# A decoder layer with self-attention, retention and experts: another order of matmuls, expert blocks and weighted sums, and a weighted sum by token with a column of ones

**Profiler page.** One profiled execution on the slowest core, in us unless ns is written; L12 is line 12 of the kernel. 1 busy time (PEld: TensorE's weight loads), 2 busy tenths in 40 slices (PEclk: granted clock), 3 DMA queues, 4 the chain that ended last, 5 costly groups with the idle time before them and its releaser, 6 DMA issues.

```text
span 1130.0 us, 24209 instructions
## 1 busy us (share of the span) xinstructions
PE 903.5 (80%) x9104; PEld 555.3 (49%) x9104; DVE 741.5 (66%) x1706; ACT 459.6 (41%) x1059; POOL 402.2 (36%) x374
## 2 busy tenths in 40 slices
PE   4566657888888887888888887888888887889876
PEld 2334344555555554555555554555555554545443
DVE  1546475849677775949676785959677785946443
ACT  2334344344444444444434344454444354442211
POOL 3234434334344424334344334334344334322100
PEclk9967789999999999999999999999999999989899
DMA  5010007080613416080624417080623407070752
GB/s 164 1 29 2 28 24 157 2 180 1 144 45 90 98 43 145 9 179 0 138 50 92 96 33 155 9 179 0 139 49 84 104 25 154 9 151 13 150 120 60
DMA packets 59474, 89.01 MB, mean 79 GB/s; under 512 B 3376, under 2 KB 22064, under 8 KB 59184
## 3 DMA queue, kind: packets, MB, share of 16 engines
q1 hardware_dynamic: 59440, 88.54, 35.4%
HBM read 83.28 MB, written 5.24 MB: 78 GB/s over the span
## 4 chain that ended last, share of the span: by engine, by line
PE 39%; DVE 33%; issue 9%; ACT 7%; POOL 6%; DMA 3%; DVEq 1%; SPq 1%; POOLq 0%; ACTq 0%
PE expert_sum L321 10%; DVE probs L759 8%; DVE hidden L693 5%; PE third L291 5%; DVE simT L767 5%; PE four L479 3%; PE four L404 3%; ACT x_tok L546 2%; PE four L417 2%; DVE stats L676 2%; PE hid L313 2%; DVE row_max L763 2%; DVE shift L685 2%; PE third L471 2%; POOL q2T L865 2%
## 5 line engine op out<-in xcount | busy, mean ns | idle before, releaser
L321 PE MATMUL expert_sum<-hidden,vals_sb 128*128 128x512 f32 x512 | 274.0, 617 | 81.0 <-DVE hidden L693 81.0
L693 DVE SCALAR_TENSOR_TENSOR hidden<-hid,gate_bc 128x512 f32<-128x512 f32 x256 | 174.7, 684 | 134.8 <-PE hid L315 119.5
L876 POOL TENSOR_TENSOR probs<-probs,row_max 128x512 f32<-128x512 f32 x128 | 133.6, 1044 | 333.4 <-DVE row_max L763 333.4
L597 ACT ACTIVATE probs<-probs 128x512 f32<-128x512 f32 x128 | 80.7, 631 | 281.2 <-POOL probs L876 281.2
L313 PE MATMUL hid<-x2T_hi,keys_hi 128*128 128x512 f32 x256 | 151.5, 592 | 25.4 <-POOL x2T_lo L851 25.4
L759 DVE TENSOR_TENSOR probs<-four,const 128x512 f32<-128x512 f32 x128 | 87.7, 685 | 112.9 <-PE four L417 92.3
L321 PEld LDWEIGHTS expert_sum<-hidden,vals_sb 128*128 128x128 f32 x512 | 90.1, 189 | 133.8 <-DVE hidden L693 117.0
L479 PE MATMUL four<-const,probs 128*128 128x128 f32 x512 | 84.3, 313 | 35.5 <-DVE simT L767 19.8
L479 PEld LDWEIGHTS four<-const,probs 128*128 128x128 f32 x512 | 70.6, 163 | 74.5 <-ACT probs L597 28.9
L315 PE MATMUL hid<-x2T_hi,keys_lo 128*128 128x512 f32 x256 | 101.4, 396 | 0.0
L314 PE MATMUL hid<-x2T_lo,keys_hi 128*128 128x512 f32 x256 | 101.0, 395 | 0.0
(11 more groups left out here) (113 smaller groups left out, 1409.5 us busy)
## 6 DMA issues: line engine op xcount, KB each, us to landing
gate_bc<-gate_rows SPq DMA_DIRECT2D x32, 1024.0 KB, 16.1
gate_bc<-gate_rows SPq DMA_DIRECT2D x64, 256.0 KB, 4.6
gate_bc<-gate_rows SPq DMA_DIRECT2D x32, 512.0 KB, 8.5
xT<-in_x_T SPq DMA_DIRECT2D x16, 256.0 KB, 10.6
cT<-in_ctx_T SPq DMA_DIRECT2D x16, 256.0 KB, 8.1
x_tok<-in_x SPq DMA_DIRECT2D x16, 256.0 KB, 8.4
out<-out_tok SPq DMA_DIRECT2D x16, 256.0 KB, 2.3
gate_bc<-in_keys_T SPq DMA_DIRECT2D x1, 1024.0 KB, 10.1
```

What stands on the lines that cost most here:

```text
L321: mm(Y[:, :], vals_sb[:, k, :], hidden[k % 2][:, :], start=(k == 0), stop=(k == BLOCKS - 1)).then_inc(pe_y, 1)
L693: v.scalar_tensor_tensor(out=hidden[k % 2][:, :], in0=HB[k % 2][:, :], scalar=0.0, in1=gate_bc[:, k, :], op0=ALU.max, op1=ALU.mult).then_i ...
L876: gp.tensor_tensor(s, s, top, ALU.subtract).then_inc(shifted, 1)
```

**Old kernel.**

| | before |
|---|---|
| median of 3 runs | 1132.32 us (1131.61 to 1133.88) |
| profiled execution, its time | 1131.78 us |
| its span | 1130.0 us |
| TensorE matmul busy | 903.5 us, 80% of the span |
| VectorE busy | 741.5 us, 66% |
| ScalarE busy | 459.6 us, 41% |
| GpSimd busy | 402.2 us, 36% |
| mean granted TensorE clock | 0.956 of 2.4 GHz |

**Task.**

```python
x = _layernorm(x + attn(x))              # 16 heads of 8, causal softmax
x = _layernorm(x + retention(x, ctx))    # queries from x, keys and values from ctx
x = _layernorm(x + experts(x))           # 32 experts of 64, best 4 gates per token
# attn
scores = jnp.where(causal, jnp.einsum('bhqk,bhsk->bhqs', q, k) * scale, -jnp.inf)
attn_out = jnp.einsum('bhqs,bhsk->bhqk', jax.nn.softmax(scores, axis=-1), v)
# retention
sim = jnp.einsum('bhnd,bhsd->bhns', _xpos(q), _xpos(k)) * _decay_mask(L, H)[None]
ret = jnp.einsum('bhns,bhsd->bhnd', sim, v)      # then normalised by head, gated, projected
# experts
gates = jax.nn.sigmoid(xt @ expert_sel.T)        # all but the best 4 of a token set to 0
scores = jax.nn.relu(jnp.einsum('nd,edf->nef', xt, keys)) * gate_full[:, :, None]
out = jnp.einsum('nef,efv->nv', scores, values)
```

**Patch.** The order on all engines is new. In pair `p`, TensorE first does the scores, and the weighted sums of pair `p-1` come just ahead of the transposes of pair `p`; before, the sums of pair `p` ended pair `p`. A block's matmul into the sum comes two blocks behind its hidden features, not one, with four buffers `hidden` where there were two, and `simT` is doubled. The joint part and the small matmuls are put in another order; two of the gates' steps (1 + e and its inverse) go from VectorE to ScalarE as a logarithm and an exponential. GpSimd waits for `shift` before it starts `k2T`.

In the self-attention the transposed weights are now the stationary operand (128x64), and the values are the moving one, 18 columns for two heads: 8 of a head and a column of ones each. The result is by token, with the sum of the weights in its ninth column. The row sums, the widened inverses and their transposes go away; a reciprocal and a product for each pair, and four transposes and a copy per tile come in.

```diff
-        hidden = [sb(f"hidden{n}", [P, TOK]) for n in range(2)]
+        hidden = [sb(f"hidden{n}", [P, TOK]) for n in range(4)]
-        simT = [sb(f"simT{n}", [P, 2, 4 * S]) for n in range(2)]
+        simT = [[sb(f"simT{m}{n}", [P, 2, 4 * S]) for n in range(2)] for m in range(2)]
-        FILL = [("joint", "first", 1), ("joint", "values", 1), ("joint", "turned", 1), ("joint", "late", 1),
+        FILL = [("joint", "first", 1), ("joint", "turned", 1), ("joint", "late", 2),
...
+            def attention(p, dst):
+                for hp in range(H // 2):
+                    for b in range(2):
+                        bank = bank_of(hp // 2, b)
+                        chunk = 2 * (bank % 2) + hp % 2
+                        last = mm(dst[S * b:S * b + S, 18 * hp:18 * hp + 18],
+                                  probsT[bank // 2][:, chunk * P + b * S:chunk * P + (b + 1) * S],
+                                  v_ext[:, b, p * H // 2 + hp, :, :], start=True, stop=True)
+                return last
...
-                        if k >= 1:
-                            if g is not None:
-                                from_experts(g, k - 1)
-                        elif e is not None:
-                            from_experts(e, BLOCKS - 1)
+                        if k < 2:
+                            if e is not None:
+                                from_experts(e, BLOCKS - 2 + k)
+                        elif g is not None:
+                            from_experts(g, k - 2)
...
+                def weighted(p):
+                    copied(p)
+                    if t is not None:
+                        pe.wait_ge(decayed, 8 * t + 2 * p + 2)
+                        last = weighted_values(p, v2_pad, ret_weights, M[:, 0:P])
+                    if a is not None:
+                        pe.wait_ge(probsT_set, 8 * a + 2 * p + 2)
+                        last = attention(p, M[:, P:P + H * (HD + 1)])
+                    last.then_inc(pe_rets, 1)
...
                     fill(f"pair{p}", "two")
+                    if r is not None and p > 0:
+                        weighted(p - 1)
                     if a is not None:
                         for n in range(2):
                             for c in range(4):
                                 last = tr(B4[:, n, c * P:(c + 1) * P], probs[n][:, c * P:(c + 1) * P], ident)
...
                     fill(f"pair{p}", "three")
+                if r is not None:
+                    weighted(PAIRS - 1)
...
-            def inverse_sums(a):
-                v.reciprocal(row_inv[0:S, :, :, :], row_sum[0:S, :, :, :]).then_inc(inv_set, 1)
+            def normalised(i, p):
+                dve.wait_ge(raw_set, 4 * i + p + 1)
+                v.reciprocal(row_inv[:, p, :], raw_tok[:, p, :, HD:HD + 1].rearrange("p h o -> p (h o)")).then_inc(inv_set, 1)
+                dve.wait_ge(inv_set, 4 * i + p + 1)
+                v.tensor_tensor(attn_tok[:, p, :, :], raw_tok[:, p, :, 0:HD],
+                                row_inv[:, p, :].rearrange("p (h o) -> p h o", o=1).broadcast_to([P, H, HD]),
+                                ALU.mult).then_inc(attn_set, 1)
...
-                            v.tensor_reduce(row_sum[:, p, n, :], seqs(probs[n][:, :]), axis=AX.X,
-                                            op=ALU.add).then_inc(sum_set, 1)
...
+                    pool.wait_ge(sh_set[0], t + 1)
                     pool.wait_ge(k2_mul, 2 * t + 2)
                     gp.tensor_tensor(k2T[:, :], k2c[:, :], k2s[:, :], ALU.add).then_inc(k2_set, 1)
```

More of the change, by code:

```diff
@@ L343, in turn, with scores @@
-                if a is not None:
-                    pe.wait_ge(xT_in, 16 * a + 16)
-                    mm(B4[:, 2, :], wkT, xT[:, :], start=True, stop=True).then_inc(pe_k, 1)
+                        if k < 2:
[3 more added lines that the diff above has]
+                            from_experts(g, k - 2)
+                def scores(p):
+                    if a is not None:
+                        if p == 0:
+                            pe.wait_ge(qT_set, a + 1)
+                            pe.wait_ge(v_set, 4 * a + 4)
+                        else:
+                            pe.wait_ge(probsT_set, 8 * a + 2 * p)
+                    if t is not None:
+                        if p == 0:
+                            pe.wait_ge(k2_set, t + 1)
+                            pe.wait_ge(v2_set, 4 * t + 4)
+                        else:
+                            pe.wait_ge(decayed, 8 * t + 2 * p)
+                        wait_apart(pe, consts_in, 16, q2_exp_set, 4 * t + p + 1)
+                    if a is not None:
+                        wait_apart(pe, consts_in, 16, k_exp_set, 4 * a + p + 1)
+                        for c in range(2):
+                            for n in range(GROUPS):
+                                rows = slice(32 * n, 32 * n + 32)
+                                last = mm(B4[S * c:S * c + S, bank_of(n, c), 0:4 * S],
+                                          qT[rows, (2 * p + c) * S:(2 * p + c + 1) * S],
+                                          k_exp[rows, p, :, c * S:(c + 1) * S], start=True, stop=True)
+                    if t is not None:
+                        for c in range(2):
+                            for n in range(GROUPS):
+                                rows = slice(32 * n, 32 * n + 32)
+                                b = n % 2 ^ c
+                                last = mm(B4[S * c:S * c + S, bank_of(n, c), 4 * S:8 * S],
+                                          k2T[rows, (2 * p + b) * S:(2 * p + b + 1) * S],
+                                          q2_exp[rows, p, :, b * S:(b + 1) * S], start=True, stop=True)
+                    last.then_inc(pe_pair, 1)
@@ new lines, in copied @@
+                def copied(p):
+                    if p > 0 and t is not None:
+                        pe.wait_ge(ret_set, 4 * t + p)
+                    if p > 0 and a is not None:
+                        pe.wait_ge(raw_set, 4 * a + p)
+                def weighted(p):
+                    copied(p)
+                    if t is not None:
+                        pe.wait_ge(decayed, 8 * t + 2 * p + 2)
+                        last = weighted_values(p, v2_pad, ret_weights, M[:, 0:P])
+                    if a is not None:
+                        pe.wait_ge(probsT_set, 8 * a + 2 * p + 2)
+                        last = attention(p, M[:, P:P + H * (HD + 1)])
+                    last.then_inc(pe_rets, 1)
@@ L350, in turn @@
                     mm(B4[:, 3, :], wk2, cT[:, :], start=True, stop=True).then_inc(pe_k2, 1)
+                    pe.wait_ge(attn_set, 4 * t + 4)
+                    for c in range(PAIRS):
+                        last = tr(B4[:, 1, c * P:(c + 1) * P], attn_tok[:, c, :, :], ident)
+                    last.then_inc(pe_attnT, 1)
                 if a is not None:
-                    mm(B4[:, 0, :], wqT, xT[:, :], start=True, stop=True).then_inc(pe_q, 1)
-                fill("joint", "first")
+                    pe.wait_ge(xT_in, 16 * a + 16)
+                    mm(B4[:, 2, :], wkT, xT[:, :], start=True, stop=True).then_inc(pe_k, 1)
                 if t is not None:
@@ L372, in turn @@
                     mm(M[:, :], head_mean, ret_sq[:, :], start=True, stop=True).then_inc(pe_var, 1)
-                fill("joint", "values")
+                fill("joint", "first")
                 if t is not None:
-                    pe.wait_ge(k2_mul, 2 * t + 1)
-                    token_values(cT, wv2c[:, :], B4[:, 3, :]).then_inc(pe_v2, 1)
                     if a is not None:
@@ L386, in turn @@
                     mm(B4[:, 1, :], wq2r[:, :], x1T[:, :], start=True, stop=True).then_inc(pe_q2, 1)
+                    token_values(cT, wv2c[:, :], B4[:, 3, :]).then_inc(pe_v2, 1)
                 fill("joint", "late")
                 for p in range(PAIRS):
[L391 to L419, removed]
@@ L420, in turn @@
-                    if r is not None:
[L421 to L441, removed]
-                    fill(f"pair{p}", "one")
[L443 to L448, removed]
@@ L449, in turn @@
-                    if f is not None and p == 3:
-                        if t is not None:
-                            pe.wait_ge(ret_set, 4 * t + 3)
-                        if a is not None:
-                            pe.wait_ge(raw_set, 4 * a + 3)
-                        pe.wait_ge(gates_set, f + 1)
-                        tr(M[:, 0:P], gates[:, :, :], ident).then_inc(pe_gates, 1)
-                    fill(f"pair{p}", "two")
+                    if r is not None:
+                        scores(p)
@@ L459, in turn @@
                             pe.wait_ge(gvar_set, f + 1)
+                        elif t is not None:
+                            pe.wait_ge(h_set[0], t + 1)
                         pe.wait_ge(yT_set, e + 2)
@@ L463, in turn @@
                         last.then_inc(pe_ytok, 1)
-                    if t is not None and p == 3:
```

(169 more changed lines are left out.)

148 lines of the change are left out of this document (42 added, 106 removed).

**Forecast.** No engine full: TensorE and VectorE hand work over in a ring. 5.6 - 2 + 2 gives 5.6 us off a 64.0 us turn, 73 us over 13 turns, plus about 5 for ramps: 1054 us (1018 to 1102).

**Outcome.** The kernel now needs 8.8% less time.

The kernel after takes 1033.24 us (median of 4 runs, 1031.13 to 1034.32), beside 1131.96 us of the kernel before on the same chip: 0.9123 of its time, with a 95% interval from 0.9105 to 0.9141.

A forecast was written before the change was run, and what follows sets the result against it.

The forecast's parts named there:

- The expert sum's wait: TensorE's wait for the block just gated on VectorE, 5.6 us a turn; nearly all of it was counted as gone.
- The weighted sums one pair later: In the pairs, these sums one pair behind take VectorE's and ScalarE's latency off TensorE's queue; counted within the 5.6 us.
- so that it can follow pairs shorter than today's: VectorE loses 5.1 us of row sums a turn and more for inverses, gains about 2 us, and can follow shorter pairs.
- The dearer weighted sum: Self-attention's 32 loads have 64 columns, not 32: estimated 1.0 us a pair, 2 us a turn more on TensorE.
- Two further waits: The ends of the pairs on ScalarE and the joint part's first block give back about 2 us a turn.
- the joint part as even: Its chain from attention output to next scores loses about 1.1 us but gains a copy of the transposed output: even.
- the ramps: Outside the 13 full turns counted, the ramps were to add about 5 us to the gain.
- the joint part's chain: From the attention's output to the next scores, expected about 1.1 us shorter, as shift took 1.28 us beside GpSimd's work.

**Why the prediction was right.**

**The main cause is the new order of the queues, with sums that lag further behind, and not the row sums taken off VectorE.** TensorE's idle time fell by 124.9 us while its work grew by 24.2 us; together that is the 100.7 us by which the span fell. With the new order alone, and the self-attention's sums left in their old form, the kernel took 1032.0 us (0.9138 of the kernel before, 0.9106 to 0.9170), where the whole change takes 1033.24 us (0.9123, 0.9105 to 0.9141). With the column of ones alone, in the old order, it took 1153.16 us, 2.1% more than the kernel before. The new order includes two steps of the gates moved from VectorE to ScalarE and a later start of one GpSimd sum, which together are 44 us of VectorE's work; what these two are worth by themselves no run shows.

**The expert sum's wait, 5.6 us a turn, was counted as gone: it went.** The profile after has 0.0 us ahead of that matmul. By itself it is worth less than its wait: with two blocks of lag put into the old order the kernel took 1102.17 us (2.6% less), because TensorE then stopped 33.2 us in 12 turns at the projection of the gate, where it had not stopped in those turns before. The stops for the queries (21.4 us) and for the low part of the experts' input (14.2 us) stayed as they had been. And the lag is needed for all the rest: with it taken out of the new kernel it took 1142.15 us, 108.9 us more, and 1.1% above the kernel before (it also has the dearer weighted sums). Lag and order are not two gains that add up; the waits that moved suggest why, as the next stop ended the same stretch when one was taken away.

**The weighted sums one pair later were counted together with that: they are worth 41.2 us.** With them put back to the end of their own pair the kernel took 1074.46 us. In that kernel TensorE waits for the second exponential 48 times in 700 us, where the whole change has 12 such waits in 660 us; in those 700 us it never waits for the copies of the transposed weights.

**The step that failed: VectorE loses the row sums, "so that it can follow pairs shorter than today's".** The pairs are as short with the row sums in place. The kernel with the new order alone has VectorE busy 501.7 us of the 660 us from 180 to 840 us, 76%, and it ends at the same time. Beside that kernel, TensorE's idle time is 33.7 us less in the whole change, and its work is 33.4 us more.

**The dearer weighted sum was put at 2 us a turn; that was its size, but not what it cost in the end.** The 32 loads of 64 columns took 1.01 us a pair, against 0.52 us with 32 columns, four times a turn; TensorE's work is 33.4 us more with them than without, in 16 tiles, 2.1 us a tile. The 33.7 us of waits that went with it paid for it. The Trainium skill, "TensorE: Matmul & The Clock Gate", in its section "LDWEIGHTS (loading the stationary operand)", says that a load's time goes with the number of columns and not with the rows. The trace agrees: twice the columns took 1.94 times as long. An estimate by that page's formula is 53 ns for one load of 64 columns; that is above the 32 ns from one load to the next in this stream, and the measurement decides.

**Two further waits were put at 2 us a turn, the joint part as even: the places were wrong, and the size came near by luck.** The two waits were to be the ends of the pairs, on ScalarE, and the joint part's first block. In the full turns of the kernel before, TensorE did not wait for ScalarE at the ends of the pairs at all. TensorE's waits other than for the expert sum were 1.8 us a turn for the expanded queries, 1.3 us at the joint part's first block for the low part of the experts' input, and 0.9 us for the first norm, and all stood in the joint part. That part's idle time fell from 4.0 to 0.35 us, and with it the part went from 20.47 to 16.80 us. The experts' first block no longer stands where it waited for GpSimd, and the retention's values and two blocks, where one stood, are now between the queries and the scores. In the pairs the expert sum's 5.6 us went, and 1.1 us of other idle time came in its place. In all, 8.2 us of idle time went from the turn (9.6 to 1.4 us), where the forecast had 7.6.

**The clock had no term in the sum.** In the turn that was read, TensorE's busy time rose by 0.3 us (54.65 to 54.94), not by the 2 us of the dearer sums, and the mean granted clock rose from 0.97 to 1.00. In the old turn it was 0.84 from 602.4 to 613.0 us. TensorE had stood still 1.90 us for a block there, and the expert sum right behind took 1.55 us, not 1.02. A stop does not always bring this: around one of 1.74 us, from 570 to 580 us, the clock stayed at 1.00.

**The sum.** The forecast was 5.6 us a turn over 13 turns and 5 us for the ramps, the turns at both ends in which not all stages have a tile. Measured are 7.3 us a turn (63.7 to 56.35 us in the mean of eleven turns). There are 12 full turns, as a tile's first and last stages lie four turns apart. They give 88 us, and the ramps the other 13 us of the span. So the turn and the ramps were both put too low.

**The order of GpSimd and VectorE around `shift`.** The prediction took about 1.1 us off the joint part's chain for this small VectorE step, and set a new copy against it. Before, `shift` started with GpSimd's sum for `k2T` and ended with it (623.61 and 1.27 us on, 624.88; shift 623.63 and 1.28, 624.91). After, it took 0.58 us and ended when GpSimd's two expansions ended (508.42 and 2.04 us on, 510.46; shift 509.90 and 0.58, 510.48). Its median is 0.164 us in both kernels. So 0.7 us came of it in that turn; what it is worth in the time of the kernel no run shows. The Trainium skill, "SBUF — State Buffer", section "SBUF: two separate sides", says that VectorE and GpSimd share one pair of ports. A VectorE operation with two inputs in SBUF and a GpSimd operation that reads SBUF exclude each other there: the first to start holds the pair for a whole instruction, and the other stands still. The trace agrees: one end for both, twice.

**What to carry to other kernels.**

Where no engine is full and one with a queue in order is busy 80%, as here, list where its queue stops. Look at each stop for what the other engine does meanwhile, and put independent work of that length there, from the pair or the block before; give it the buffers that it needs. Take the stops of one stretch together: here removing one alone gave 2.6%, all of them 8.8%. Work taken off an engine that is busy 66% need not be time, and where it adds work to the engine that is nearly full, it can cost; once the stops are gone, count what each form costs on that engine.

**What the runs showed that was not expected.**

The first 180 us ran at a granted clock of 0.70 in the kernel after, and at 0.86 in the kernel before; the profile of the kernel with the lag alone had 0.68, and that with the sums in their own pair 0.65. In the first 60 us it was 0.63 after and 1.00 before, with 34.1 and 30.2 us of TensorE busy. With the lag taken out of the new kernel it was 1.00 there, with 33.9 us busy. The mean clock does differ from one execution to the next: seven executions of the kernel before had 0.927 to 0.955, with times from 1127.19 to 1134.45 us. Whether the first 60 us differ in the same way, one profile of each kernel cannot tell.

The cost of a stop can be more than the stop. With the expert sum one block behind in the new kernel, TensorE's idle time was 72.2 us more, and the same matmuls were busy 37.8 us longer, at a lower granted clock in the full turns (0.97, not 1.00). How much of the 37.8 us is the clock was not separated: the first matmuls behind a stop are also recorded longer at the full clock (1.13 us, not 1.02).
